# Integer weights loaded with a cast in the DMA instead of a staged load and a ScalarE cast

### Which function is being tuned?

```python
xn = _layernorm(x)                                # x: (4, 512, 512) f32
qkv = xn @ Wqkv + bqkv                            # Wqkv: (512, 384), head size 128
attn = softmax(q @ k.T * scale) @ v @ Wo + bo
gate_w = gate_t.astype(f32) * gate_s[:, None]     # gate_t, up_t: (1792, 512) int32
up_w = up_t.astype(f32) * up_s[:, None]
down_w = down_t.astype(f32) * down_s[:, None]     # down_t: (512, 1792) int32
hidden = silu(xn @ gate_w.T) * (xn @ up_w.T)
out = x + attn * silu(hidden @ down_w.T)
```

### Which lines change?

The staging slots, their loads by SyncE and the twelve casts on ScalarE go. GpSimd issues twelve DMAs whose source is int32 and whose destination is the float16 weight tile: the three blocks of index 0 between its work on xn and on Q, K and V of element 0, and the other nine behind the latter, ahead of its loop. The down blocks are written as 14 pieces of 128 values in each partition. TensorE waits for the gate and up transfers before the gate products of element 0, and for the down transfers before the first down product.

```diff
--- before.py
+++ after.py
@@ -89,8 +89,6 @@
 
         hid_sb = sb("hid_sb", [P, 2, FC, S], F16)
         hid_hi, hid_lo = hid_sb[:, 0], hid_sb[:, 1]
-        w_stage = hid_sb[:].rearrange("p a c s -> p (a c s)").bitcast(I32)[:, 0:3 * FF].rearrange(
-            "p (n f) -> p n f", n=3)
         gate_w = sb("gate_w", [P, HC, FF], F16)
         up_w = sb("up_w", [P, HC, FF], F16)
         down_w = sb("down_w", [P, FC, H], F16)
@@ -179,7 +177,6 @@
         gu_scale_made = sem("gu_scale_made")
         scales_made = sem("scales_made")
         rows_made = sem("rows_made")
-        w_cast = sem("w_cast")
 
         ln_step = sem("ln_step")
         xn_made = sem("xn_made")
@@ -239,12 +236,6 @@
             def load_x(b, t):
                 sp.dma_start(x_sb[:, t, :], x_tiles[b, t]).then_inc(x_loaded[t], 16)
 
-            def load_w(b, n):
-
-                if b >= 1:
-                    sp.wait_ge(w_cast, (b - 1) * 3 + (n + 1))
-                sp.dma_start(w_stage[:, n, :], (gate_rows, up_rows, down_t)[n][b]).then_inc(w_loaded[n], 16)
-
             def reload_x(b):
                 for t in range(TT):
                     sp.wait_ge(xn_made, (b - 1) * TT + (t + 1))
@@ -258,20 +249,10 @@
                     wqkv_loaded[n], 16)
             sp.dma_start(wo_sb[:], wo).then_inc(wo_loaded, 16)
             reload_x(1)
-            for n in range(3):
-                load_w(0, n)
             sp.dma_start(bo_row[:], bo.to_broadcast([P, H])).then_inc(rows_loaded, 16)
             sp.dma_start(half_down_s[:], down_s.to_broadcast([P, H])).then_inc(rows_loaded, 16)
             reload_x(2)
-            load_w(1, 0)
-            load_w(1, 1)
-            load_w(1, 2)
-            load_w(2, 0)
-            load_w(2, 1)
             reload_x(3)
-            load_w(2, 2)
-            for n in range(3):
-                load_w(3, n)
 
             sp.wait_ge(xn_made, B * TT)
             for t in range(TT):
@@ -318,8 +299,19 @@
                     nc.gpsimd.tensor_tensor(attn[:, b, t, :], attn[:, b, t, :], bo_row[:],
                                             ALU.add).then_inc(attn_made, 1)
 
+            def load_weights(b):
+
+                pool.dma_start(gate_w[:, b, :], gate_rows[b]).then_inc(w_loaded[0], 16)
+                pool.dma_start(up_w[:, b, :], up_rows[b]).then_inc(w_loaded[1], 16)
+                pool.dma_start(down_w[:, :, bass.ts(b, H // B)],
+                               down_t[b].rearrange("p (c h) -> p c h", c=FC)).then_inc(w_loaded[2], 16)
+
             take_xn_lo(0)
+            load_weights(0)
             take_qkv_lo(0)
+            load_weights(1)
+            load_weights(2)
+            load_weights(3)
             pool.wait_ge(rows_loaded, 32)
             with pool.Fori(0, B - 1) as b:
                 take_xn_lo(b + 1)
@@ -383,14 +375,6 @@
 
                 nc.scalar.activation(o_f32[:], bank, ACT.Identity, bias=bias[:, 2:3],
                                      scale=1.0 / PROBS_SCALE).then_inc(o_read, 1)
-
-            def turn_weights(b, n):
-
-                act.wait_ge(w_loaded[n], (b + 1) * 16)
-                dst, src = (gate_w, up_w)[n % 2][:, b, :], w_stage[:, n, :]
-                if n == 2:
-                    dst, src = down_w[:, :, bass.ts(b, H // B)], src.rearrange("p (c h) -> p c h", c=FC)
-                nc.scalar.activation(dst, src, ACT.Copy).then_inc(w_cast, 1)
 
             def evacuate_attn(b, bank):
                 for t in range(HT):
@@ -446,24 +430,17 @@
             act.wait_ge(wqkv_lo_made, 3)
             evacuate_q(0, first=True)
             evacuate_k(0)
-            turn_weights(0, 0)
             evacuate_v(0)
-            turn_weights(0, 1)
             with act.Fori(0, B - 1) as b:
                 evacuate_xt(b + 1)
                 exponentials(b)
-                turn_weights(b, 2)
                 evacuate_q(b + 1)
                 evacuate_k(b + 1)
                 take_pt_hi(b, range(TT))
-                turn_weights(b + 1, 0)
                 evacuate_o(b, KO_BANK)
                 evacuate_v(b + 1)
-                turn_weights(b + 1, 1)
                 evacuate_attn(b, row_bank)
-            turn_weights(B - 1, 2)
             exponentials(B - 1)
-            act.wait_ge(w_cast, 3 * B)
             act.wait_ge(scales_made, 2)
             gate_chunk(0, 0)
             gate_chunk(0, 1)
@@ -896,7 +873,8 @@
 
 
             scores(B - 1)
-            pe.wait_ge(w_cast, 3 * B)
+            pe.wait_ge(w_loaded[0], 16 * B)
+            pe.wait_ge(w_loaded[1], 16 * B)
             pe.wait_ge(v_read, B)
             pe.wait_ge(o_read, B - 1)
             gate_chunk(0, 0)
@@ -920,6 +898,7 @@
             for c in range(6, FC):
                 gate_chunk(0, c)
             pe.wait_ge(attn_done, HT * B + PRIMED)
+            pe.wait_ge(w_loaded[2], 16 * B)
             down_group(0)
             with pe.Fori(1, B) as i:
                 for c in range(FC):
```

### Where does the old version spend its time?

How to read it: one execution, slowest core, us unless ns; L and a number is a source line. 1 busy time by engine, 2 the same in 40 slices (tenths; PEclk the granted TensorE clock), 3 DMA queues, 4 the chain that set the end, 5 groups by cost and what they waited for, 6 DMA issues and landing times.

```text
span 409.3 us, 5896 instructions
## 1 busy us (share of the span) xinstructions
PE 390.3 (95%) x2078; PEld 203.6 (50%) x2078; DVE 227.5 (56%) x436; ACT 154.9 (38%) x247; POOL 111.0 (27%) x99
## 2 busy tenths in 40 slices
PE   7879969889999999999999999999999999999995
PEld 7545545446454444455444445644444564444445
DVE  4899999995754444454444444544443364444335
ACT  3554757648753333112333311133332013333201
POOL 0526254362331253100333320033332003333200
PEclk9598989999999999999999999999999999999999
DMA  6837451415000000004000001310000121000011
GB/s 207 304 146 257 166 208 47 170 53 192 2 0 0 2 0 2 26 26 150 8 2 0 2 0 51 110 43 0 0 0 0 51 89 65 0 0 0 0 51 51
DMA packets 10638, 25.37 MB, mean 62 GB/s; under 512 B 1536, under 2 KB 3072, under 8 KB 10624
## 3 DMA queue, kind: packets, MB, share of 16 engines
q1 hardware_dynamic: 10192, 25.17, 17.4%
q10 hardware_dynamic: 432, 0.02, 0.1%
HBM read 20.99 MB, written 4.19 MB: 62 GB/s over the span
## 4 chain that ended last, share of the span: by engine, by line
PE 77%; DVE 15%; issue 3%; ACT 2%; DMA 1%; SPq 1%; DVEq 0%; ACTq 0%
PE psum L754 48%; PE psum L867 24%; DVE xn L537 2%; DVE xn_hi L543 2%; PE psum L765 2%; DVE stats L492 2%; DMA wqkv_sb<-in_wqkv 1%; DVE row_max L551 1%; DVE pt_sb L589 1%; DVE rs_u L524 1%; DVE wqkv_lo L684 1%; DVE probs L564 1%; ACT xnT L349 1%; ACT probs L372 1%; PE psum L823 1%
## 5 line engine op out<-in xcount | busy, mean ns | idle before, releaser
L331 POOL TENSOR_TENSOR hid_sb<-wqkv_sb,hid_sb 128x512 f16<-128x512 f32 x56 | 64.6, 1154 | 210.9 <-ACT hid_sb L406 210.9
L628 DVE SCALAR_TENSOR_TENSOR xn<-xn,psum 128x512 f32<-128x512 f32 x56 | 38.5, 687 | 108.8 <-ACT xn L403 108.8
L867 PE MATMUL psum<-down_w,hid_sb 128*128 128x512 f16 (+1 forms) x560 | 97.6, 336 | 0.0
L754 PE MATMUL psum<-xn_hi,gate_w 128*128 (+1 forms) x224 | 84.9, 379 | 0.0
L754 PE MATMUL psum<-xn_lo,gate_w 128*128 (+1 forms) x224 | 84.9, 379 | 0.0
L754 PE MATMUL psum<-xn_hi,up_w 128*128 (+1 forms) x224 | 84.9, 379 | 0.0
L754 PE MATMUL psum<-xn_lo,up_w 128*128 (+1 forms) x224 | 84.9, 379 | 0.0
L867 PEld LDWEIGHTS psum<-down_w,hid_sb 128*128 128x128 f16 x560 | 54.8, 98 | 43.0
L406 ACT ACTIVATE hid_sb<-wqkv_sb 128x512 f16<-128x512 f32 x56 | 35.3, 630 | 86.0 <-DVE wqkv_sb L633 86.0
L403 ACT ACTIVATE xn<-psum,tanh_scale 128x512 f32<-128x512 f32 x56 | 38.5, 687 | 43.0 <-PE psum L754 43.0
L633 DVE SCALAR_TENSOR_TENSOR wqkv_sb<-xn,hid_scale,psum 128x512 f32<-128x512 f32 x56 | 41.9, 748 | 2.0
(11 more groups left out here) (112 smaller groups left out, 413.9 us busy)
## 6 DMA issues: line engine op xcount, KB each, us to landing
x_sb<-in_x SPq DMA_DIRECT2D x32, 256.0 KB, 3.4
hid_sb<-in_gate_t SPq DMA_DIRECT2D x4, 896.0 KB, 5.4
hid_sb<-in_up_t SPq DMA_DIRECT2D x4, 896.0 KB, 6.3
hid_sb<-in_down_t SPq DMA_DIRECT2D x4, 896.0 KB, 4.7
out<-xnT SPq DMA_DIRECT2D x12, 256.0 KB, 2.0
out<-xnT SPq DMA_DIRECT2D x8, 128.0 KB, 1.7
wqkv_sb<-in_wqkv SPq DMA_DIRECT2D x2, 384.0 KB, 5.5
wo_sb<-in_wo SPq DMA_DIRECT2D x1, 256.0 KB, 5.8
```

Of the source, the lines that this page charges most:

```text
L331: nc.gpsimd.tensor_tensor(hid_lo[:, c, :], hidden[:, c % 2, :], hid_hi[:, c, :], ALU.subtract).then_inc(lo_made, 1)
L628: nc.vector.scalar_tensor_tensor(out=gate_act[:, c % 2, :], in0=gate_tanh[:, c % 2, :], scalar=1.0, in1=gate_bank(c), op0=ALU.add, op1=ALU ...
L754: last = nc.tensor.matmul(out, stationary, moving, start=(n == 0), stop=(n == len(terms) - 1))
L867: last = nc.tensor.matmul(down_bank(n, lo, hi), half[:, c, bass.ts(t, P)], down_w[:, c, lo:hi], start=(c == 0 and half is hid_hi), stop=(c ...
```

### How fast was the old version?

| | kernel before |
|---|---|
| time, median of 3 runs | 410.97 us (410.63 to 411.96) |
| span of the profiled execution | 409.3 us |
| TensorE matmul busy | 390.3 us (95%) |
| VectorE busy | 227.5 us (56%) |
| ScalarE busy | 154.9 us (38%) |
| GpSimd busy | 111.0 us (27%) |
| HBM read, written | 20.99 MB, 4.19 MB |

### What was expected?

The prediction took VectorE to bound the attention loop; nine GpSimd issues (12.6 us) start the low halves 12.1 us late, slack of 1.5 and about 3.3 us leaves about 7 us, giving 418 us, range 410 to 431 us.

### What happened to the run time?

The kernel needs nearly the same time, 0.42% more.

| | before | after |
|---|---|---|
| time, median of 20 runs each | 411.81 us (410.63 to 413.16) | 413.32 us (411.71 to 415.69) |
| ratio to before, 95% interval | | 1.0042 (1.0027 to 1.0058) |
| span of the profiled execution | 409.3 us | 411.2 us |
| ScalarE busy | 154.9 us | 136.6 us |
| GpSimd busy | 111.0 us | 120.3 us |

The kernel became slower by 0.42%, some 1.7 us (0.0042 of 411.8 us; the medians differ by 1.5 us). ScalarE lost 18.3 us of work, and GpSimd gained 9.3 us: the page now counts the DMA issues of GpSimd as its busy time.

What follows compares the result with a forecast made beforehand.

Steps and rivals of the forecast that it cites:

- What bounds the kernel where the change acts: Attention loop: VectorE bounds, ScalarE's 1.70 us casts stand beside the chain; removing some 20 us gives at most about 1 us.
- The main cause: GpSimd, from 33.8 us: nine DMA issues come before the low halves of xn, which TensorE reads; low halves 12.1 us late.
- The first three issues: GpSimd: the first three DMA issues fall into an idle stretch and cost nothing.
- the price of an issue: GpSimd: 1.4 us on average per DMA issue, an estimate, three times SyncE's 0.45 us; 12.6 us for nine.
- the prediction's own sum: Low halves 12.1 us late, less TensorE's slack of 1.5 us and VectorE's of about 3.3 us: about 7 us stays, once.
- TensorE's slack: TensorE's reading of the low halves of xn: its slack hides 1.5 us of their lateness.
- VectorE's slack: About 3.3 us between when the probabilities could be ready without the cast and when VectorE takes them hides more lateness.
- the passes behind can't win it back: Later passes, bound by VectorE and then TensorE, can't recover the about 7 us lost once.
- The casting transfers themselves: The weight transfers have tens of microseconds until the gate products.

### Why was the prediction right in direction and wrong in size?

**What bounds the kernel where the change acts: right for two passes of three.** The prediction said that VectorE bounds the attention loop, that ScalarE's twelve casts of 1.7 us stand beside the chain of waits, and that removing 20 us of ScalarE work gives at most about 1 us. With neither the casts nor any DMA issued by GpSimd (the weight tiles filled with a constant), GpSimd starts its low halves of xn in the three passes at 34.28, 60.05 and 85.89 us, against 34.27, 60.03 and 85.87 us with the casts: no gain in the first two passes. The last pass has no layer norm work for VectorE, and there the casts were on the chain, by 0.6 us: from the transposes of the probabilities to the second half of V it took 6.18 us before and 5.57 us after the change. The kernel without casts and issues took 411.5 us against 411.7 us, ratio 0.9985 (0.9968 to 1.0002), so its gain isn't established.

**The main cause: right.** The prediction said that the nine DMA issues which GpSimd gets ahead of its low half of xn of element 1 hold up TensorE. The trace of the kernel after has them from 33.53 to 40.37 us, the low halves 6.1 us late, and TensorE waiting for them for 4.3 us. The control that shows it kept everything of the kernel before and only added twelve small casting DMAs of 0.2 MB in all at that place: they take 7.0 us of GpSimd, TensorE waits 4.2 us, and the kernel takes 414.06 us against 411.39 us, ratio 1.0077 (1.0055 to 1.0099). The same twelve issues behind the low halves give 1.0020 (1.0009 to 1.0030), and the nine real ones moved behind them give 1.0014 (1.0003 to 1.0026), against 1.0042 (1.0027 to 1.0058) for the change. So the loss is GpSimd's time in the issues, at the one place where TensorE waits for GpSimd next. It is not the lateness of the weights. The first three issues cost nothing that shows, as predicted: GpSimd takes the last low half of element 0 at 32.25 us, against 32.45 us before.

**The step that failed: the price of an issue.** The prediction took 1.4 us for one, three times the 0.45 us of SyncE, and so 12.6 us for nine. They took 6.8 us, 0.76 us each: 0.55 us for a block of 3,584 bytes per partition and 1.09 us for a down block in 14 pieces per partition, twice the price for 14 times the pieces. With 6.8 us in place of 12.6 us, the prediction's own sum (6.3 us late, less 1.5 and 3.3 us of slack) gives 1.5 us where it gave 7, and 1.7 us was measured (0.42% of 411.8 us).

**That sum meets the result by errors that nearly cancel.** The first pass lost 2.6 us, so that 3.5 us of a lateness of 6.1 us were hidden and not 4.8 us. The term that fell short is TensorE's slack. The prediction took 1.5 us, which holds if the low-half products keep their old speed. But after its waits TensorE ran them at a granted clock of 0.62 (44 to 48 us), where before it had 1.00: the last five took 2.29 us, all eight 1.89 us before. They ended 5.8 us late (at 47.70 and not at 41.94 us), so only 0.3 us of the 1.5 us was left. VectorE's slack held: the prediction took 3.3 us, and VectorE began its part of the probabilities 2.35 us late (49.18 against 46.83 us), so 3.4 us were hidden. Another 0.2 us were lost up to the normalised xn, as V came late from TensorE. The sum is then 6.1 less 0.3 less 3.4 plus 0.2, or 2.6 us. Against this, the last pass gave 0.6 us back, which the prediction had ruled out with the words that the passes behind can't win it back. Together that is 2.0 us, close to the 1.9 us between the spans. That the prediction's own sum lands near it with the right price of an issue is luck.

**GpSimd's effect on VectorE changed place too, but not the time here.** When the low halves move, VectorE's four casts of xn_hi fall from 3.79 us to 1.85 us, and two of its normalisations rise from 0.86 us to 3.00 us. VectorE stood idle for 1.29 us behind them, waiting for Q, so neither is on the chain.

**The casting transfers themselves: right, as far as seen.** Blocks landed 5 to 19 us after their issue (medians 7.3 to 11.0 us by matrix, against 4.7 to 6.3 us for the staged loads), but nobody waited for a weight. The twelve issues spread over idle stretches of GpSimd, with all the traffic, still gave 1.0022 (1.0010 to 1.0034) and not the gain I then expected. In that trace VectorE's operations at three places beside a down issue take 1.3 us more in all (a pair of normalisations 1.21 us and not 0.86 us). Beside twelve small issues, with one piece per partition, such a pair keeps its 0.86 us, and so does a single normalisation beside blocks in flight (0.49 us against 0.48 us). This is a second, smaller price, read from traces and not isolated. The Trainium skill (SBUF — State Buffer, section "SBUF: two separate sides") states that GpSimd and some VectorE operations share a pair of ports as an exclusive lock. The traces agree for GpSimd's tensor operations (0.86 us becomes 3.00 us beside them). By the Trainium skill's warning in that section GpSimd's descriptor writing waits for VectorE; in the traces here the stretching was also seen on the side of VectorE (0.16 us becomes 0.77 us).

**Open.** Five of the 20 executions of the kernel after have spans of 412.3 to 413.5 us with mean clocks of 0.978 to 0.982, while the other 15 lie at 409.9 to 411.2 us. The 60 spans measured of the kernel before in three of the comparisons reach 409.8 us at most. The mean time of the 15 is 1.2 us above that of the kernel before, the mean of all 20 is 1.8 us above, so the five make up about 0.6 us of it. Whether the longer wait of TensorE brings these executions about wasn't traced.

### What carries over to other kernels?

A DMA issued by GpSimd is work of GpSimd, 0.55 to 1.1 us each here, and it stands in the order of that engine's program: look for what GpSimd does next and who waits for it, and count the issues ahead of it, before the bytes. Work taken from an engine beside the chain is worth only what the stage where it was on the chain gives, here 0.6 us of 18.3 us, and only where TensorE had kept its clock. An engine that has waited may also come back slower: here TensorE's clock fell to 0.62 after 4.3 us of waits and took 1.2 us of its slack. Moving issues into idle stretches recovers part of the loss but isn't free: with VectorE bounding beside them, 0.9 us stayed.

### What did the runs show of the hardware?

- The price of an issue on GpSimd hardly depends on the bytes: twelve issues of 64 columns took 6.96 us (0.58 us each), a block of 1,792 columns 0.55 us. Cutting the destination in 14 pieces per partition doubled it to 1.09 us.
- A VectorE operation on four columns, with two inputs in SBUF, took 1.01 us beside a GpSimd subtraction and 1.65 us when that started later, against 0.16 us alone: it ended when GpSimd did. A short operation can be the most expensive of its stretch.
- The granted clock moves where time is lost. In the profile of before the low stretch lay in 56 to 64 us (0.79), where VectorE bounds, and cost nothing that shows in the chain; in four of the six experiments it lay in 84 to 92 us, and in the run without casts and issues TensorE, whose stretch was then on the chain, came to the transposes of the probabilities 1.1 us later. That is more than the whole relief of ScalarE. Where TensorE came late in this way, ScalarE's casts cost nothing either: the stretch behind took 5.67 us both with casts and without.
